# A routed FFN around an attention: placement loop written out, pair weights moved beside the experts, shared expert's up-projection moved one block ahead

## What was changed

It does three things, in both FFN layers.

1. In `route`, TensorE's loop over the 128 placement matmuls becomes straight-line code, with constant semaphore values.
2. The pair weights (for each pair: compare the slot keys of a token with the pair's key, multiply by the weights, sum over the experts) leave `route`. In the unrolled expert loop VectorE does one token tile's part per round of four expert tiles: a compare, a product and a reduction over `[128, 4, 32]`, one of them after each of the first three tiles. `slot_key`, `slot_weight` and `slot8` live on into `experts`, with 39 instead of 32 tiles, the rest zero; 39 is the number of rounds.
3. In `combine`, TensorE, ScalarE and VectorE run straight-line code. TensorE does the up-projection of block b+1 ahead of the down-projection of block b, and VectorE makes block b+1's hidden tile after the second token tile of block b. The hidden tile has two buffers.

```diff
-def skewed(eng, count, unroll, step):
+def skewed(eng, count, unroll, step, beside=None):
     with eng.Fori(0, rounds) as i:
         for u in range(unroll):
             inside(i, u)
+            if beside is not None:
+                beside(i, u)
...
 # route, TensorE
-                with pe.Fori(0, NT // 2) as i:
-                    for w in range(2):
-                        for k in range(TOPK):
-                            b = w * TOPK + k
-                            pe.wait_ge(sem("onehot"), i * (2 * TOPK) + (b + 1))
...
-                            carried(pe, sem("seen_pe"))
-                            pe.matmul(psI[:, 0:NJ], at_row[:, b, :], at_tile[:, b, :],
-                                      start=False, stop=False, skip_group_check=True).then_inc(sem("placed"), 1)
+                for t in range(NT):
+                    for k in range(TOPK):
+                        b = t % 2 * TOPK + k
+                        pe.wait_ge(sem("onehot"), t * TOPK + (k + 1))
...
+                        pe.matmul(psI[:, 0:NJ], at_row[:, b, :], at_tile[:, b, :],
+                                  start=False, stop=False, skip_group_check=True).then_inc(sem("placed"), 1)
 # route, VectorE
-                for k in range(TOPK):
-                    for t in range(NT):
-                        mark(v.scalar_tensor_tensor(A1[:, t, :], A2[:, t, :], slot8[:, t, k:k + 1], TW[:, t, :],
-                                                    ALU.is_equal, ALU.mult, accum_out=pair_weight[:, t, k:k + 1]))
-                    join()
 # experts, VectorE
+                def weigh(i, u):
+                    one = [P, TOPK, E]
+                    key, weight = (ap[:, bass.ds(i, 1), :].to_broadcast(one) for ap in (slot_key, slot_weight))
+                    if u == 0:
+                        v.tensor_tensor(match[:, 0, :, :], key,
+                                        slot8[:, bass.ds(i, 1), 0:TOPK].rearrange("p a k -> p (a k)").unsqueeze(2).to_broadcast(one),
+                                        ALU.is_equal).then_inc(sem("matched"), 1)
+                    elif u == 1:
+                        v.wait_ge(sem("matched"), i + 1)
+                        v.tensor_tensor(match[:, 1, :, :], match[:, 0, :, :], weight, ALU.mult).then_inc(sem("weighted"), 1)
+                    elif u == 2:
+                        v.wait_ge(sem("weighted"), i + 1)
+                        v.tensor_reduce(pair_weight[:, bass.ds(i, 1), :].rearrange("p a k -> p (a k)"), match[:, 1, :, :], AX, ALU.add)\
+                         .then_inc(sem("summed"), 1)
+                    else:
+                        v.wait_ge(sem("summed"), i + 1)
...
-                skewed(v, NJ, U, step)
+                skewed(v, NJ, U, step, weigh)
 # combine, TensorE
-                with pe.Fori(0, NB) as b:
...
+                def down(b):
+                    pe.wait_ge(sem("s_hid"), (b + 2) * HSC)
                     for u in range(TPB):
-                        t = b * TPB + u
-                        if u == 0:
-                            pe.wait_ge(sem("s_hid"), b * HSC + 2 * HSC)
-                        pe.wait_ge(sem("z_added"), t + 1)
+                        pe.wait_ge(sem("z_added"), b * TPB + (u + 1))
                         for m in range(HSC):
-                            last = pe.matmul(psZ[u % 2][:, :], hid[:, m, u * P:(u + 1) * P], ws2[:, m, :],
+                            last = pe.matmul(psZ[u % 2][:, :], hid[:, b % 2, m, u * P:(u + 1) * P], ws2[:, m, :],
                                              start=(m == 0), stop=(m == HSC - 1))
                         last.then_inc(sem("z_ready"), 1)
...
+                up(0)
+                for b in range(NB):
+                    if b + 1 < NB:
+                        up(b + 1)
+                    down(b)
 # combine, VectorE
-                with v.Fori(0, NB) as b:
...
+                hidden(0)
+                for t in range(NT):
+                    b, u = t // TPB, t % TPB
+                    v.wait_ge(sem("z_ready"), t + 1)
...
+                    for k in range(TOPK):
...
+                        v.scalar_tensor_tensor(X[:, t, :], Y[:, u * TOPK + k, :], pair_weight[:, t, k:k + 1],
+                                               X[:, t, :], ALU.mult, ALU.add).then_inc(sem("y_used"), 1)
...
+                    if u == 1 and b + 1 < NB:
+                        hidden(b + 1)
```

More of the change, by code:

```diff
@@ L32 @@
 NJ = T * TOPK // P + E
+NW = (NJ - 4) // 4
 BIG = 32768.0
@@ L224, in ffn, with route @@
         pair_slot = sb(f"pair_slot{L}", [P, NT, TOPK], I32, keep)
-        pair_weight = sb(f"pair_weight{L}", [P, NT, TOPK], F32, keep)
-        route(nc, a, L, sem, sb, pb, X, XNT, WE, env, ident, xn_d, slot_token, tile_expert, pair_slot, pair_weight)
-        experts(nc, L, sem, sb, pb, WE, ident, xn_d, pair_d, slot_token, tile_expert, env)
+        pair_weight = sb(f"pair_weight{L}", [P, NW, TOPK], F32, keep)
+        with ExitStack() as late:
+            slot_key = sb(f"slot_key{L}", [P, NW, E], F32, late)
+            slot_weight = sb(f"slot_weight{L}", [P, NW, E], F32, late)
+            slot8 = sb(f"slot8{L}", [P, NW, 8], F32, late)
+            route(nc, a, L, sem, sb, pb, X, XNT, WE, env, ident, xn_d, slot_token, tile_expert, pair_slot,
+                  slot_key, slot_weight, slot8)
+            experts(nc, L, sem, sb, pb, WE, ident, xn_d, pair_d, slot_token, tile_expert,
+                    slot_key, slot_weight, slot8, pair_weight, env)
         combine(nc, a, L, sem, sb, pb, X, XNT, pair_d, pair_slot, pair_weight, env)
-def route(nc, a, L, sem, sb, pb, X, XNT, WE, env, ident, xn_d, slot_token, tile_expert, pair_slot, pair_weight):
+def route(nc, a, L, sem, sb, pb, X, XNT, WE, env, ident, xn_d, slot_token, tile_expert, pair_slot,
+          A2, TW, slot8):
     U = 4
@@ L242, in route @@
         A1 = sb(f"A1{L}", [P, NT, E], F32, c)
-        A2 = sb(f"A2{L}", [P, NT, E], F32, c)
-        TW = sb(f"TW{L}", [P, NT, E], F32, c)
         M = sb(f"M{L}", [P, NT, E], BF16, c)
@@ L247, in route @@
         top8 = sb(f"top8{L}", [P, NT, 8], F32, c)
-        slot8 = sb(f"slot8{L}", [P, NT, 8], F32, c)
         row1 = sb(f"row1{L}", [P, NT], F32, c)
@@ L317, in _ @@
                 pool.memset(slot_token[:, NJ:], 0)
+                pool.memset(A2[:, NT:, :], 0.0)
+                pool.memset(TW[:, NT:, :], 0.0)
+                pool.memset(slot8[:, NT:, :], 0.0)
                 pool.memset(ones[:, :], 1.0)
@@ L422, in _ @@
                 pe.sem_inc(sem("placed"), 2 * TOPK)
-                with pe.Fori(0, NT // 2) as i:
-                    for w in range(2):
-                        for k in range(TOPK):
-                            b = w * TOPK + k
-                            pe.wait_ge(sem("onehot"), i * (2 * TOPK) + (b + 1))
[L428 to L431, removed]
-                            carried(pe, sem("seen_pe"))
-                            pe.matmul(psI[:, 0:NJ], at_row[:, b, :], at_tile[:, b, :],
-                                      start=False, stop=False, skip_group_check=True).then_inc(sem("placed"), 1)
+                for t in range(NT):
+                    for k in range(TOPK):
+                        b = t % 2 * TOPK + k
+                        pe.wait_ge(sem("onehot"), t * TOPK + (k + 1))
+                        if k == 0:
+                            pe.wait_ge(sem("row_onehot"), t + 2)
+                        elif k >= TOPK // 2:
+                            pe.wait_ge(sem("act_onehot"), t * (TOPK // 2) + (k - TOPK // 2) + 1 + TOPK)
+                        pe.matmul(psI[:, 0:NJ], at_row[:, b, :], at_tile[:, b, :],
+                                  start=False, stop=False, skip_group_check=True).then_inc(sem("placed"), 1)
                 pe.matmul(psI[:, 0:NJ], zeros[:, :], zrow[:, :], start=False, stop=True).then_inc(sem("all_placed"), 1)
@@ L496, in _ @@
                 link(v.tensor_tensor(A1[:, :, :], A1[:, :, :], M[:, :, :], ALU.mult))
[L497 to L500, removed]
+                mark(v.scalar_tensor_tensor(TW[:, 0:NT, :], SC[:, :, :], 0.5, A1[:, :, :], ALU.mult, ALU.mult))
+                link(v.tensor_tensor(A2[:, 0:NT, :], by_tile(psR[:, :]), base[:, :].unsqueeze(1).to_broadcast([P, NT, E]), ALU.add))
+                link(v.tensor_scalar(A2[:, 0:NT, :], A2[:, 0:NT, :], -1.0, BIG, ALU.mult, ALU.add))
+                link(v.tensor_tensor(A2[:, 0:NT, :], A2[:, 0:NT, :], A1[:, :, :], ALU.mult))
                 for t in range(NT):
@@ L503, in _ @@
                 join()
-                link(v.tensor_scalar(pv[:, :, :], slot8[:, :, 0:TOPK], 0.0, None, ALU.is_gt))
-                link(v.tensor_scalar(pf[:, :, :], slot8[:, :, 0:TOPK], -1.0, BIG, ALU.mult, ALU.add))
+                link(v.tensor_scalar(pv[:, :, :], slot8[:, 0:NT, 0:TOPK], 0.0, None, ALU.is_gt))
+                link(v.tensor_scalar(pf[:, :, :], slot8[:, 0:NT, 0:TOPK], -1.0, BIG, ALU.mult, ALU.add))
                 link(v.tensor_tensor(pf[:, :, :], pf[:, :, :], pv[:, :, :], ALU.mult))
```

(46 more changed lines are left out.)

## The computation

```python
# x: (1, 4096, 256); E = 32 experts of width H = 128, TOP_K = 4, capacity C = 4 * P // E
def ffn(x):                                   # x is layer-normalised
    scores = softmax(x @ Wg)                  # (T, 32)
    weights, indices = top_k(scores, 4)
    for e in range(32):
        tok = the (at most C) tokens that chose e, w = their weights
        y[tok] += (silu(x[tok] @ W1[e]) * (x[tok] @ W3[e])) @ W2[e] * w[:, None]
    z = (silu(x @ Ws1) * (x @ Ws3)) @ Ws2     # shared expert, hidden width 256
    return y + z

x = x + 0.5 * ffn(layernorm(x))
x = x + attention(layernorm(x))               # 16 heads of 16
x = x + 0.5 * ffn(layernorm(x))
```

## The kernel as it stood

| what | us |
|---|---|
| median of three runs | 3411.94 |
| the profiled execution's own time | 3412.96 |
| its span in the trace | 3411.2 |
| TensorE busy | 2832.3 (83%) |
| ScalarE busy | 2318.1 (68%) |
| VectorE busy | 927.4 (27%) |
| GpSimd busy | 665.6 (20%) |
| first layer, products of gate and up-projection (L631), first to last of 160 | 183.6 to 455.9 |
| second layer, 3200 to 3400 us: busy TensorE / VectorE / GpSimd | 104.33 / 86.43 / 120.75 |

### Its profile

One profiled execution on the slowest core, in us unless ns is written; L12 is line 12 of the kernel. 1 busy time (PEld: TensorE's weight loads), 2 busy tenths in 40 slices (PEclk: granted clock), 3 DMA queues, 4 the chain that ended last, 5 costly groups with the idle time before them and its releaser, 6 DMA issues. The chain is left out here.

```text
span 3411.2 us, 58405 instructions
## 1 busy us (share of the span) xinstructions
PE 2832.3 (83%) x16839; PEld 1057.5 (31%) x16840; DVE 927.4 (27%) x2768; ACT 2318.1 (68%) x2818; POOL 665.6 (20%) x810
## 2 busy tenths in 40 slices
PE   4489974494999999999999999999999764899753
PEld 4178742251111111111111111111111261687422
DVE  5844434552010100101010101010000158444344
ACT  1544420144999999999999999999999614344200
POOL 0255556403000000000000000000000012555564
PEclk9999987697999999999999999999999865899877
DMA  6145452423001001001010010010000220454523
GB/s 187 60 134 155 150 117 83 126 74 64 3 4 22 4 3 22 4 3 23 2 23 3 4 22 4 3 21 4 2 4 3 78 76 0 122 156 150 119 88 113
DMA packets 130575, 190.74 MB, mean 56 GB/s; under 512 B 21280, under 2 KB 102176, under 8 KB 128800
## 3 DMA queue, kind: packets, MB, share of 16 engines
q1 hardware_dynamic: 98528, 108.64, 11.5%
q0 software_dynamic: 27648, 75.53, 8.6%
q10 hardware_dynamic: 4224, 4.19, 0.4%
HBM read 116.59 MB, written 71.70 MB: 55 GB/s over the span
## 5 line engine op out<-in xcount | busy, mean ns | idle before, releaser
L1328 ACT ACTIVATE probs<-psS 128x1536 f32<-128x1536 f32 (+1 forms) x1376 | 1851.7, 1452 | 10.2 <-PE psS L1280 6.2
L1300 PE MATMUL psO<-probs,values 128*32 128x512 f32 x8192 | 1095.7, 607 | 0.4 <-ACT probs L1328 0.4
L1280 PE MATMUL psS<-RA 51*128 51x512 f16 x4096 | 825.0, 384 | 115.9 <-ACT probs L1328 87.9
L1280 PEld LDWEIGHTS psS<-RA 51*128 51x128 f16 x4096 | 151.5, 93 | 1145.4 <-ACT probs L1328 1110.7
L1350 DVE COPY sums<-psO 128x512 f32<-128x512 f32 x32 | 22.1, 691 | 1689.4 <-PE psO L1300 1689.4
L1390 POOL TENSOR_TENSOR RA<-RA,pbias 128x1024 f32<-128x1024 f32 x8 | 18.7, 2354 | 1895.1 <-DMA RA<-x_d 1895.1
L574 POOL DMA_INDIRECT xg<-xn_d,index x320 | 304.9, 953 | 223.3 <-issue 194.8
L599 PE MATMUL psH<-WE,xgt 128*128 x1280 | 340.7, 389 | 2.3 <-DVE xgt L626 2.3
L1300 PEld LDWEIGHTS psO<-probs,values 128*32 128x32 f32 x8192 | 161.6, 108 | 437.7 <-issue 424.8
L701 POOL DMA_INDIRECT Y<-pair_d,pair_slot x256 | 244.4, 955 | 161.1 <-issue 76.7
L646 ACT ACTIVATE gate<-psH 128x128 f32<-128x128 f32 x320 | 88.7, 277 | 243.3 <-PE psH L599 222.1
(11 more groups left out here) (209 smaller groups left out, 1930.8 us busy)
## 6 DMA issues: line engine op xcount, KB each, us to landing
pair_d<-ob SPq DMA_DIRECT2D x320, 128.0 KB
RA<-part_d SPq DMA_DIRECT2D x96, 128.0 KB
xn_d<-xn SPq DMA_DIRECT2D x64, 128.0 KB, 1.7
part_d<-parts SPq DMA_DIRECT2D x32, 256.0 KB, 2.5
xg<-xn_d,index POOLq DMA_INDIRECT x320
RA<-in_x SPq DMA_DIRECT2D x8, 512.0 KB, 8.7
WE<-in_W SPq DMA_DIRECT2D x1, 4096.0 KB, 23.5
Y<-pair_d,pair_slot POOLq DMA_INDIRECT x256
```

Of the source, the lines that this page charges most:

```text
L1280: last = pe.matmul(psS[m % 2][:, (u - first[m]) * BLK:(u - first[m] + 1) * BLK], K[r][rows, kt * P:(kt + 1) * P], Q[r][rows, at:at + BLK], ...
L1300: last = pe.matmul(psO[q % 2][32 * j:32 * (j + 1), :], values[:, r, j % 2, kt, :], probs[:, m % RING, at:at + BLK], start=(kt == 0), stop= ...
L1328: act.activation(probs[:, m % RING, 0:n], psS[m % 2][:, 0:n], ACT.Exp, scale=SCALE).then_inc(sem("exped"), 1)
```

## Forecast, written ahead of the run

Each stage bounded by another engine: routing's placement by VectorE, experts at TensorE's pace, combine by GpSimd's gathers (floor about 160 us). Gains 45 + 8 + 42 = 95 us take 3412 to 3317 us, range 3290 to 3355.

## Timing with the edit

Run time went down by 1.7%.

| | before | after |
|---|---|---|
| median of four runs each, us | 3411.97 | 3353.62 (3351.93 to 3357.91) |
| ratio | | 0.9829, 95% interval 0.9812 to 0.9846 |
| profiled execution / its span | 3412.96 / 3411.2 | 3355.15 / 3353.4 |

What follows compares the result with a forecast made beforehand.

Steps and rivals of the forecast that it cites:

- 3370 us: Whole kernel: the forecast's approximate time if only the combine fails to gain; no separate chance given.
- Pair weights: Routing, between placement and first expert gather: 128 vector instructions with nothing beside them, 22.5 us per layer, all goes, 45 us.
- The three operations per four expert tiles: Experts: added vector operations of an estimated 0.3 us fit into VectorE's 0.75 us idle for ScalarE; cost 0.
- Placement loop written out: Routing: takes register work and a jump off TensorE, but VectorE nearly fills the stage; 4 us per layer, 8 in all.
- Combine: Combine: VectorE stays ahead, so GpSimd's 28.4 us of buffer waits per layer go; net 21 us per layer, 42 in all.
- What the new order costs at its start: Combine's start: one up-projection stands ahead of the first down-projection, giving back about 7 us per layer.

## Review

### Why the forecast had the direction and missed the size

The main cause of the measured 58 us is the routing: in the two layers together it became 57 us shorter, 40 from moving the pair weights out and 17 from writing the placement loop out, and nothing else moved by more than 4.2 us. The forecast was 3317 us; 3354 lies at the upper edge of its range, 3290 to 3355. That it lies inside is luck: without the 9 us that the placement loop gave beyond its forecast, the failed combine would have put the kernel at about 3362. For that failure the forecast had named 3370 us, which its range did not hold.

- **Pair weights, forecast 45 us, measured 40.** The forecast took out all 22.5 us per layer of vector work that stood between the placement and the slot table, since nothing ran beside it. It did leave the path. But the last placement matmuls had run beside its first part: in the first layer VectorE's one-hots for the matmuls ended at 151.2 us and the last matmul started at 153.5. With the weights gone the slot table waits for those matmuls, so each layer gained 20.1 or 20.2 us (21.0 and 21.1 down to 0.9). The three operations per four expert tiles, 0.28 to 0.29 us each, fitted into VectorE's wait for ScalarE, as forecast: the two expert stages grew by 2.4 us in all, and in the kernel with only the loop written out, which lacks these operations, they grew by 3.2.
- **Placement loop written out, forecast 8 us, measured 17.** The term was mis-sized. The forecast took VectorE's busy time as the limit of the stage and counted only the 5.0 us that VectorE visibly waited for TensorE. The stage went from 49.0 and 46.4 us to 39.3; with the loop written out and nothing else it was 39.3 in both layers, the whole kernel 15 us faster. VectorE's one-hots, unchanged, then took 34.9 us instead of 39.5: neighbours overlap in the record, 0.31 us long and as little as 0.23 us apart, so short waits for TensorE had counted as busy time.
- **Combine, forecast 42 us, measured 4.** This step failed. The forecast said that straight-line code and the hidden tile made in mid-block would keep VectorE ahead of GpSimd, so that GpSimd's 28.4 us of waiting for free buffers per layer would go and its gathers would run at 1.25 us each. VectorE's issue stalls did go (39.7 us down to 0.2 in the first layer). GpSimd's waiting did not: 31.5 us. The forecast had read these two as cause and effect, and both were effects. When GpSimd issues gathers back to back, TensorE's signals to ScalarE and VectorE are held: a gate that follows the up-projection by 0.04 us early in a burst of 32 gathers starts 16 to 23 us late at its end. GpSimd runs out of free buffers and stops for 8 us, and the mean is 1.5 us per gather, as before the change with shorter bursts and stops. With the combine of before put back into the changed kernel the time was 3355.87 us, the same. With the gathers 1.55 us apart every hold was gone in both layers, in the new order of TensorE's work, though at that distance the combine took 204 us. With four small memsets of GpSimd behind each gather (1.30 us apart) no gate was over 2.0 us late, and the combine fell from 195 to 187 us. With half the bytes per gather the combine's 195 us stayed and gates were still up to 23 us late in the second layer (13 in the first), so the amount of data does not explain them.
- **What the new order costs at its start** (one more up-projection ahead of the first down-projection, forecast about 7 us per layer) was read rightly: the first addition comes 22.5 us after the first gather instead of 17.2. It did not decide the end.

The forecast of 3317 us is thus 37 us too low: 38 in the combine and 2 in the experts, less 4 of more gain in the routing. What path the signals share with the gathers stays open. Each gather comes with DMA packets (48 of them: 1536 for 32 gathers), 16 semaphore steps and records of the trace, and no run took one of these away alone; every time here comes from an execution whose span and clock were recorded, so that the recording adds to the holds is not ruled out.

### What to carry to other kernels

A wait for buffers freed late and a stall of the engine that frees them can have one common cause; before counting the wait as gain, look whether a third engine's bursts line up with both. Here two quite different orders of work gave the same 1.5 us per gather, and the sign was that two consumers woke together, 4 to 5 us after the end of a burst of 32 gathers, however early their producer was done. Pacing the gathers a little below their top rate was faster than issuing them back to back: four tiny memsets behind each gather (1.30 us from one to the next) took the change from a ratio of 0.9829 to 0.9784. Too much was slower: at 1.55 us the ratio was 0.9868. And the busy time of an engine whose instructions overlap in the record can hide its waits: look at the distance of their starts too.

### What the runs showed of the hardware

GpSimd's gathers at 1.25 us each, 16 to 32 in a row, hold other engines up. In the changed kernel's bursts of 32 (first layer), signals that TensorE gave 22 us and more after the start reached ScalarE and VectorE 4.5 to 5.1 us after the burst's end; on one given 17 to 18 us after the start VectorE began 11 to 13 us later, still within the burst, the last 6.6 to 8.0 us of them idle; the gates within its first 12.5 us followed by 0.04 us. VectorE's signal to TensorE took 0.06 us in such a burst, at 583.45. With 1.54 us from gather to gather no gate was late. In the loops of the kernel before, the same stretches show as steps of VectorE's sequencer that come in multiples of 0.70 us; from the chain of waits of before, inside one burst of its second layer:

```profile
3342.30 0.55 DVEq L751
3343.01 0.49 DVE RA L751
3343.57 0.70 DVEq L750
3344.27 0.70 issue
3344.99 0.69 DVEq L753
```

The lines with DVEq (VectorE's sequencer) or issue are waits that need nothing or a bit of register arithmetic; in the first 8 us of a burst nearly every such step takes 0.02 to 0.07 us. So the expensive waits of a loop need not be the loop's fault.
